# Rotation and gate in front of a turn's first scan, query copies in front of the copies of u

### What does this kernel compute?

```python
q_rope = _rope(q_rope)                                   # rotation of the queries
q_states = jnp.concatenate((q_nope, q_rope), axis=-1)
scores = jnp.einsum('bgrqd,bgkd->bgrqk', qg, k_states) / jnp.sqrt(dqk)
attn = jax.nn.softmax(jnp.where(causal, -jnp.inf, scores), axis=-1)
...
def step(state, inp):                                    # the recurrence, 512 steps
    d, b, c, u = inp
    state = state * jnp.exp(d[..., None] * A) + (d * u)[..., None] * b[:, None, :]
    return state, jnp.einsum('bdn,bn->bd', state, c)
...
y = y + D[None, :, None] * x                             # x is u
y = y * silu(z)                                          # the gate; z: normalised stream
```

### What was edited?

On VectorE, `rotate(i, 0)` moves from place -1 to place -3, in front of the first `feed` (place -2); `gate(i)` stays at place -1 and comes in front of the first `scan` in place of behind it. On ScalarE, the copies of the nope queries come in front of the copies of u.

```diff
                     if n == FIRST + 3:
-                        take_u(i)
                         nope(i, 0)
                         nope(i, 1)
+                        take_u(i)
...
+                        if n == FIRST + 1:
+                            rotate(i, 0)
+                        if n == FIRST + 3 and not first:
+                            gate(i)
                         if s >= 0 and scanning:
                             scan(i, s)
                         elif s >= 0:
                             feed(i, s)
                         if n == FIRST + 3:
-                            rotate(i, 0)
-                            if not first:
-                                gate(i)
                             second_zeros(i)
```

### What did one profiled run look like?

One profiled execution on the slowest core, in us unless ns is written; L12 is line 12 of the kernel. 1 busy time (PEld: TensorE's weight loads), 2 busy tenths in 40 slices (PEclk: granted clock), 3 DMA queues, 4 the chain that ended last, 5 costly groups with the idle time before them and its releaser, 6 DMA issues. The chain is left out here.

```text
span 1302.1 us, 16070 instructions
## 1 busy us (share of the span) xinstructions
PE 1024.8 (79%) x5405; PEld 576.6 (44%) x5426; DVE 1008.7 (77%) x1006; ACT 710.1 (55%) x1435; POOL 472.9 (36%) x187
## 2 busy tenths in 40 slices
PE   5468897995888799688878968888932378999997
PEld 3235554543554554345555435555412133444443
DVE  2669899577989968798996779999896799534434
ACT  3567677455767745666775566777203134444342
POOL 0115555212555531244554124556563245101010
PEclk9679998987899998788999988999965589999999
DMA  9026666502756560276666016666700600202020
GB/s 310 3 64 129 130 146 137 123 10 56 193 124 138 129 147 8 51 177 131 145 130 159 30 45 173 135 147 141 202 0 32 238 1 1 97 1 97 0 97 32
DMA packets 44584, 133.76 MB, mean 103 GB/s; under 512 B 7440, under 2 KB 8208, under 8 KB 35296
## 3 DMA queue, kind: packets, MB, share of 16 engines
q0 software_dynamic: 9216, 67.11, 26.5%
q1 hardware_dynamic: 25952, 48.80, 11.0%
q10 hardware_dynamic: 9344, 16.91, 3.9%
HBM read 52.98 MB, written 8.52 MB: 47 GB/s over the span
## 5 line engine op out<-in xcount | busy, mean ns | idle before, releaser
L1346 POOL TENSOR_TENSOR ring<-ring,c_sb 128x2048 f32<-128x2048 f32 x44 | 199.3, 4530 | 186.1 <-DVE ring L1126 186.1
L574 PE MATMUL SC<-k_sb,queries 128*128 128x512 f32 (+3 forms) x512 | 193.7, 489 | 62.6 <-ACT probs L842 39.4
L1126 DVE TENSOR_TENSOR_SCAN ring<-dA,ring 128x2048 f32<-128x2048 f32 x44 | 198.0, 4500 | 0.5 <-ACT dA L854 0.2
L854 ACT ACTIVATE dA<-dt,A 128x511 f32<-128x511 f32 x256 | 169.8, 722 | 18.5 <-DVE dA L1202 18.5
L842 ACT ACTIVATE probs<-SC,nmax 128x128 f32<-128x128 f32 (+3 forms) x256 | 132.8, 529 | 57.6 <-DVE nmax L1094 57.3
L574 PEld LDWEIGHTS SC<-k_sb,queries 128*128 128x128 f32 x512 | 84.6, 206 | 123.9 <-ACT probs L842 68.0
L818 ACT ACTIVATE probsT<-TR 128x512 f32<-128x512 f32 (+1 forms) x192 | 95.9, 527 | 72.0 <-PE TR L589 71.3
L1550 DVE SCALAR_TENSOR_TENSOR hlo<-hid,hscale,hhi 128x512 f16<-128x512 f32 x64 | 66.2, 1041 | 86.2 <-ACT hhi L1609 86.2
L1094 DVE TENSOR_REDUCE nmax<-SC 128x2 f32<-128x256 f32 (+3 forms) x128 | 103.5, 811 | 32.5 <-PE SC L576 32.3
L1346 POOL TENSOR_TENSOR padded<-padded,c_sb 128x2048 f32<-128x2048 f32 x20 | 90.9, 4546 | 101.3 <-DVE padded L1126 101.3
L709 PE MATMUL SC<-wo_sb,heads_out 128*128 128x512 f32 x256 | 121.7, 633 | 4.4 <-DVE xs L1058 4.4
(11 more groups left out here) (196 smaller groups left out, 1857.8 us busy)
## 6 DMA issues: line engine op xcount, KB each, us to landing
y<-ring POOLq DMA_DIRECT2D x44, 1024.0 KB, 7.9
y<-padded POOLq DMA_DIRECT2D x20, 1024.0 KB, 8.4
c_sb<-c_scratch ACTq DMA_DIRECT2D x64, 256.0 KB, 3.8
xn<-in_x SPq DMA_DIRECT2D x5, 1024.0 KB, 8.4
zn<-x_scratch SPq DMA_DIRECT2D x5, 1024.0 KB, 7.0
xs<-in_x SPq DMA_DIRECT2D x4, 1024.0 KB, 12.9
queries<-rot SPq DMA_DIRECT2D x64, 64.0 KB, 2.0
x_scratch<-xs SPq DMA_DIRECT2D x4, 1024.0 KB, 4.4
```

What stands on the lines that cost most here:

```text
L574: mm(o[:, e, 0:keys], q_sb[:, g % 2, 2 * a + e, qt * P:(qt + 1) * P], k_sb[:, g, 0:keys], start=True, stop=False)
L854: last = nc.scalar.activation(dA[s % 2][:, m, 1:S], dt[:, m, 1:S], ACT.Exp, scale=A[:, m, s:s + 1])
L1126: V.tensor_tensor_scan(r, dA[s % 2][:, :, :].rearrange("p m l -> p (m l)"), r, 0.0, ALU.mult, ALU.add)\
L1346: G.tensor_tensor(by_rows(ring[s % 3]), by_rows(ring[s % 3]), c_sb[:, s % 2, :].unsqueeze(1).broadcast_to([P, NI, S]), ALU.mult).then_inc( ...
```

### What were the times without the change?

| what | value |
|---|---|
| time, median of 3 runs | 1302.49 us (1301.92 to 1302.6) |
| the profiled execution: time, span | 1303.87 us, 1302.1 us |
| busy share of the span: TensorE, VectorE, ScalarE, GpSimd | 79%, 77%, 55%, 36% |
| scans into `ring`, VectorE (L1126) | 44 of 4500 ns |
| products with C, GpSimd (L1346, `ring`) | 44 of 4530 ns, idle before them 186.1 us, all of it ended by a scan |
| starts of the four gates' first pass (L1069) | 303.4 us the first, 983.0 us the last |

### Did it help?

The edit saved 1.5% of the run time.

The changed kernel takes 1283.45 us (median of 4 runs, 1282.67 to 1283.49), the kernel before 1302.55 us (median of 4): ratio 0.9846, 95% interval 0.9834 to 0.9857, faster by 1.5%. The profiled executions' spans are 1281.6 us and 1302.1 us.

What follows compares the result with a forecast made beforehand. Waits at each turn's start, through TensorE, ScalarE and VectorE, were taken to delay row_max; 4.2 to 6.2 us saved a turn, about 5 in the first, make 17 to 24 us, likeliest 20: 1282.5 us, range 1276 to 1293.

Steps and rivals of the forecast that it cites:

- The value projection waits for the rotation only because that stands behind the scan.: Turn start: rotation behind the 4.42 us first scan idles TensorE 7.51 us; moved, value projection ends near 300.5.
- The gate's first pass shrinks from 5.00 us, as GpSimd's product comes behind it.: VectorE at turn start: gate and scan end at 312.7 with the old 5.00 us gate, at 310.0 with 2.3.
- The query projection takes 3.6 us behind the key copies: TensorE at turn start: key copies end at 303.3, then the query projection takes 3.6 us to 306.9.
- So the first row maximum comes 4.2 to 6.2 us sooner in three turns and 5 us in the first, 17 to 24 us in all.: VectorE: row_max starts between 310.7 and 312.8 instead of 316.98; four turns save likeliest 20 us.
- Most of it stays.: Behind row_max: VectorE was the densest engine there, so most of the 17 to 24 us should stay.
- Slower, if the first scan and GpSimd's chain set the turn.: Gate delays first scan some 8.5 us; three turns lose about 2 us each, giving 1308 us; slower 0.06.
- The query copies go in front of the copies of u.: ScalarE at turn start: second query copy ends near 308, u copies take 2.5 us more, to 310.5.

### Why the prediction came out

The kernel was forecast at 1282.5 us (1276 to 1293) and took 1283.45 us, against 1302.55 us before. The main cause was named rightly: at the start of each of the four turns the first score and its row maximum stand behind a row of waits that runs through all engines, and the rotation and the gate in front of the first scan shorten that row. With these two moves alone, the copies of u left in front of the query copies, the kernel kept all of the gain (ratio 0.9822, with the full change 0.9846). The four starts, each counted to its second scan from the memset that ends the front work of a turn, are 15.6 us shorter together. But one step of the sum was mis-sized, and that the total came within 1 us of the forecast is in part luck: 5.6 of the 20.5 us between the two traces lie in stretches for which no gain was forecast (2.0 us ahead of the first turn's start, 3.6 us between the second and the sixteenth scan).

- *The value projection waits for the rotation only because that stands behind the scan.* Right: the wait fell from 7.51 to 0.80 us. It isn't the gain by itself. With the rotation moved alone the kernel took 2.6 us less, since ScalarE then waited 7.95 us for the gate instead; with the rotation left behind the scan, the gate moved in front of it and the query copies first, the value projection waited 16.01 us and the kernel was 19.2 us slower. The wait for the gate, behind the one for the rotation in the same row, had to go too.
- *The gate's first pass shrinks from 5.00 us, as GpSimd's product comes behind it.* Right: 2.29 us. In the run with rotation and query copies moved and the gate left behind the scan, product and second pass took 6.38 us each and the kernel gave back 7 us. A pass and the product each read two tensors from SBUF, and one visibly waits for the end of the other. The Trainium skill, page "SBUF — State Buffer", section "SBUF: two separate sides", says that VectorE with two SBUF inputs and GpSimd reading SBUF share a port pair under an exclusive lock: the one that starts first has it for its whole instruction, and the other is blocked. The trace agrees: in that run the product, started 0.25 us behind the first pass, ended 4.4 us after it, about a product's own 4.5 us, and the second pass ended 2.1 us after the product, about a pass's own 2.29 us.
- *The query projection takes 3.6 us behind the key copies* (303.3 to 306.9 in the forecast). This is the step that failed: it did start when the key copies ended, but took 6.35, 6.14 and 5.88 us in turns two to four (5.37 in the first), against 3.60, 3.67 and 4.02 before (4.66). The old 3.6 us were those of a TensorE that had just run the value projection at a granted clock of 0.52 and come up to 1.00; in the new order TensorE idles 4.52 us ahead of the query projection and runs it at 0.57 on average (second turn; 0.50 from 299.09 to 302.20 us). The cost of the half clock had not gone with the wait of 7.51 us, it had moved to the next projection. With four matmuls put into the gap the projection took 3.67 us at 1.00 there, and the kernel's ratio went from 0.9846 to 0.9805. The Trainium skill, page "TensorE: Matmul & The Clock Gate", section "What's actually happening", says that the clock is passed at a half or in full by how busy TensorE has lately been; the granted 0.50 and 1.00 in these traces are those two levels.
- *So the first row maximum comes 4.2 to 6.2 us sooner in three turns and 5 us in the first, 17 to 24 us in all.* Measured 3.9 to 4.2 and 3.3 us, 15.3 us in all, below the forecast. In turns two to four the projection's extra length is the difference: with the gap filled and the projection at 3.67 us, their row maxima came 6.3, 6.7 and 6.1 us sooner than before, and the forecast had 6.2 us for a gate pass as short as it was. In the first turn the filling brought only 0.7 us, to 3.9; there the order of the copies cost more, for with the copies of u left in front of the query copies that turn gained 4.7 of the 5 us.
- *Most of it stays.* All of it stayed, and some came on top. Between the second and the sixteenth scan the change's trace is 3.6 us shorter. In the second turn most of its share is one round of 11.91 us at a granted clock of 0.86 that took 10.31 us at 1.00. That stretch varies from kernel to kernel (549.8 to 554.6 us in the seven traces) and does not follow the length of the start, so I don't put it down to the change; what decides in which round the clock falls stays open.
- *Slower, if the first scan and GpSimd's chain set the turn.* In the second turn the first scan did come later by 8.1 us, counted from that memset (18.39 us after it, in place of 10.28), and GpSimd waited 14.16 us for it in place of 5.66. It cost nothing that can be seen: its sums are next needed by the fourth state.
- *The query copies go in front of the copies of u.* The sum took this over from the change and put no price on it. Once the gate is early it has one: with the copies of u ahead of the query copies the start was 1.2 to 1.8 us shorter a turn. With the rotation early and the gate late the swap is worth much (ratio 0.9902 with it, 0.998 without): the gate's move and this swap are two ways out of the same wait.

### What carries over to other kernels?

When one wait at a stage's start is long, write down the queue of each engine up to the first instruction that keeps its engine busy, and look for the next wait that would end there; a removed wait is worth only the distance to that one. Durations of TensorE are to be taken over with the granted clock of their stretch: ask what the engine does just before them in the new order. And a VectorE pass over two SBUF tensors is better not placed beside a GpSimd operation that reads SBUF too, where either is waited for.

### What did the runs show of the hardware?

- Four added matmuls (3.60 us of TensorE at full clock, a turn) made the kernel shorter by about 5 us (ratio 0.9805 against 0.9846), by the clock of the projection behind them, which had run at 0.57 after a gap of 4.52 us.
- With the gate's first pass and GpSimd's product started within 0.25 us of each other, the gate's two passes, 2.29 us each when alone, took 8.65 us together, and the product was stretched from 4.5 to 6.38 us.
- Parts of a kernel that a change doesn't touch moved by up to 4.8 us between traces (549.8 to 554.6 us, second to sixteenth scan); a difference of a few us between two kernels should be looked for in its stretch before it is believed. The largest of these differences lay in one round of each turn: 11.78 to 11.92 us at a granted clock of 0.86, against 10.31 us at 1.00.
